# Second layer's experts: Silu and product of a chunk ahead of the preceding chunk's cast and subtraction, downs three chunks behind

## The chip, the cores and the metric

The kernel runs as one program on the 8 cores of one Trainium2 chip (two dies, cores 0 to 3 and 4 to 7). The metric is the device time in microseconds of the slowest core. Each core works on its own share of the tokens; two batches of 2048 tokens are split over four cores each, and from the second layer's attention on a core keeps only its own 512 tokens. In the stage that the change touches no core waits for another.

## The reference

Two layers of adaptive normalisation, attention and experts. What the change touches is the last stage, the experts of the second layer. Cut to that:

```python
h = _layernorm(x) * (1 + cb) + sb
x = x + gb * _L1_ffn_ref(h, router_w, w_gate, w_up, w_down)

def _L1_ffn_ref(x, router_w, w_gate, w_up, w_down):   # D = 128, D_FF = 512, 8 experts, top 2
    scores = softmax(xf @ router_w.T)
    topk_scores, topk_ids = top_k(scores, 2)
    topk_scores = topk_scores / topk_scores.sum(-1, keepdims=True)
    cw = (one_hot(topk_ids, 8) * topk_scores[..., None]).sum(1)
    def body(acc, inputs):
        wg, wu, wd, w = inputs
        h = silu(xf @ wg) * (xf @ wu)
        return acc + w[:, None] * (h @ wd), None
    out, _ = scan(body, zeros_like(xf), (w_gate, w_up, w_down, cw.T))
```

All eight experts are computed for every token and weighted with `cw`, which is zero outside the two chosen ones.

## The kernel before

The stage works on 8 experts (E1) of 4 chunks (FC) of 128 hidden units, so 32 chunks (CHUNKS), numbered n = 4m + c for chunk c of expert m. Tokens (512, GW) lie along the free dimension. Every fp32 operand is split into a rounded part and the rest, so that each product takes three matmuls (rounded by rounded, rest by rounded, rounded by rest). For a chunk the engines do this:

- TensorE, `up(n)`: three matmuls into a gate bank and three into an up bank (line 1903). Two gate banks and three up banks go round.
- ScalarE, Silu of chunk n: reads the gate bank, writes SILU (line 920).
- VectorE, `hidden(n)`: product of the up bank and SILU into HS (line 1403).
- ScalarE, cast of chunk k: rounds HS into HPART[0] (line 915).
- VectorE, `second_half(k)`: HS minus HPART[0] into HPART[1], the rest (line 1397). This text calls it the subtraction.
- TensorE, `down(n)`: three matmuls of HPART into the expert's output bank (line 1914). Two output banks go round; HPART has four places (HALVED).
- VectorE, once for each expert: `shared_out(m)` multiplies the output bank with gate and share (line 1411), `accumulated(m)` adds it up (line 1419). This text calls them the weighting and the adding. The last expert's are done in halves behind the loop (lines 1443 and 1448).

Each engine carries out its own queue in order; the order is written out by hand in one loop for each engine, and semaphores join them. Before the change:

- TensorE at step n: `up(n)`, then `down(n - 2)` (DOWN_LAG is 2). At n = 2 the router's shares are turned between the two (`turn_shares`, line 1922).
- ScalarE at step n: cast of chunk n - 1 (HALVES_LAG is 1), then Silu of chunk n.
- VectorE at step n: subtraction of chunk n - 1, then, at every fourth step (n = 4m + 6), the weighting of expert m, then product of chunk n, then the adding of expert m.

The cast of chunk k waits for the product of chunk k, and for `down(k - 4)` because of HPART's four places. `down(n)` waits for the subtraction of chunk n. `up(n)` waits for the Silu of chunk n - 2 (gate bank) and for the product of chunk n - 3 (up bank). At steps 13 to 15 ScalarE also rounds the three weight matrices of the eighth expert (CAST_AT, line 926), after which GpSimd computes their rests (`rest_of_weights`, line 668).

Of the kernel before, what the change touches and what calls it, by code (L numbers as in the profile page):

```python
# [8 lines left out]
ACT = mybir.ActivationFunctionType  # L9
# [20 lines left out]
FC = FF // P  # L30
# [63 lines left out]

CHUNKS = E1 * FC
HALVES_LAG = 1
DOWN_LAG = 2
CAST_AT = range(13, 16)
WARM = 1


def weighted_at(n):


    m, c = divmod(n - HALVES_LAG - DOWN_LAG, FC)
    return m if c == FC - 1 and 0 <= m < E1 - 1 else None


# [34 lines left out]
def build(nc, d, out):  # L143
    with ExitStack() as ctx:
        def sem(name):
            return ctx.enter_context(nc.semaphore(name))
# [29 lines left out]
        EPS = sb("EPS", [P, 1])  # L176

        FIRST = sb("FIRST", [P, sum(n for _, n in FIRST_PARTS)])
        SCRATCH = sb("SCRATCH", [P, N])
        OE = sb("OE", [P, P])  # L180

        l0 = ExitStack()
        with l0:
# [26 lines left out]
            QUARTERS = sb0("QUARTERS", [P, E0])  # L210
            FOURS = sb0("FOURS", [P, P])
            SECOND = sb0("SECOND", [P, sum(n for _, n in SECOND_PARTS)])
            OROW = sb0("OROW", [P, P])
            REORDER = sb0("REORDER", [P, GROUPS, E0])
# [52 lines left out]
        HS, SILU = moe[:, 0:HIDDEN, :], moe[:, HIDDEN:, :]  # L267
# [150 lines left out]
        s_g = sem("s_g")  # L418
        s_u = sem("s_u")
        s_sg = sem("s_sg")  # L420
# [13 lines left out]
        s_hs = sem("s_hs")  # L434
# [62 lines left out]
        def gate_bank(n):  # L497
            return BANK[n % 2]

        def up_bank(n):  # L500
            return BANK[2 + n % 3]
# [182 lines left out]
        def _(act):  # L684
# [222 lines left out]
            act.activation(LEAD[:, :], LEAD[:, :], ACT.Tanh, scale=0.5).then_inc(s_pexp, 1)  # L907

            for n in range(CHUNKS + HALVES_LAG):
                k = n - HALVES_LAG  # L910
                if k >= 0:
                    act.wait_ge(s_hs, k + 1)
                    if k >= HALVED:
                        act.wait_ge(s_dn, k - HALVED + 1)
                    act.activation(HPART[0][:, k % HALVED, :], HS[:, k % HIDDEN, :], ACT.Copy).then_inc(s_hhi, 1)  # L915
                if n < CHUNKS:
                    if n >= 2:
                        act.wait_ge(s_hs, n - 1)
                    act.wait_ge(s_g, n + 1)
                    act.activation(SILU[:, n % 2, :], gate_bank(n), ACT.Silu).then_inc(s_sg, 1)  # L920

                if n in CAST_AT:
                    k = n - CAST_AT[0]
                    act.wait_ge(s_we[RING % 2], 48 * (RING // 2 + 1))
                    act.wait_ge(s_dn, FC)
                    i = act.activation(WPART[0][:, 0, k, :], WG[:, RING % 2, k, :], ACT.Copy)  # L926
                    if n == CAST_AT[-1]:
                        i.then_inc(s_whi, 1)

        @block.vector  # L930
        def _(dve):
# [430 lines left out]
            def best_places():  # L1362

                for t in range(OWN):
                    i = dve.max_index(WHICH[:, t, :], BEST[:, t, :], RL[:, t, :])
                i.then_inc(s_route, 1)
                dve.wait_ge(s_route, 3)
                dve.tensor_copy(WHICHF[:, :, :], WHICH[:, :, 0:2]).then_inc(s_route, 1)
                dve.wait_ge(s_route, 4)
                for k in range(2):  # L1370
                    i = dve.tensor_tensor(HOT[:, k, :, :], EIGHT[:, :].unsqueeze(1).to_broadcast([P, OWN, E1]),
                                          WHICHF[:, :, k:k + 1].to_broadcast([P, OWN, E1]), ALU.is_equal)
                i.then_inc(s_route, 1)

            def best_shares():

                dve.wait_ge(s_pexp, 1)
                dve.tensor_scalar(SHARE[:, 0, :], LEAD[:, :], 0.5, 0.5, ALU.mult, ALU.add)
                dve.tensor_scalar(SHARE[:, 1, :], LEAD[:, :], -0.5, 0.5, ALU.mult, ALU.add).then_inc(s_route, 1)
                dve.wait_ge(s_route, 6)  # L1380
                for k in range(2):
                    i = dve.tensor_tensor(HOT[:, k, :, :], HOT[:, k, :, :],
                                          SHARE[:, k, :].unsqueeze(2).to_broadcast([P, OWN, E1]), ALU.mult)
                i.then_inc(s_route, 1)
                dve.wait_ge(s_route, 7)
                dve.tensor_tensor(CW[:, :, :], HOT[:, 0, :, :], HOT[:, 1, :, :], ALU.add).then_inc(s_cw, 1)

            def shares_turned():

                dve.wait_ge(s_cwt, 1)  # L1390
                dve.tensor_copy(CWT[:, :], SHARE_BANK[0:E1, :]).then_inc(s_cwl, 1)

            def second_half(k):
                dve.wait_ge(s_hhi, k + 1)
                if k >= HALVED:
                    dve.wait_ge(s_dn, k - HALVED + 1)
                dve.tensor_tensor(HPART[1][:, k % HALVED, :], HS[:, k % HIDDEN, :], HPART[0][:, k % HALVED, :],  # L1397
                                  ALU.subtract).then_inc(s_hlo, 1)

            def hidden(n):  # L1400
                dve.wait_ge(s_u, n + 1)
                dve.wait_ge(s_sg, n + 1)
                dve.tensor_tensor(HS[:, n % HIDDEN, :], up_bank(n), SILU[:, n % 2, :], ALU.mult).then_inc(s_hs, 1)  # L1403

            def shared_out(m):

                dve.wait_ge(s_dn, FC * (m + 1))
                dve.wait_ge(s_cwb[m % 2], 16 * (m // 2 + 1))
                if m:
                    dve.wait_ge(s_acc, m)  # L1410
                dve.scalar_tensor_tensor(out=SHARED_OUT, in0=out_bank(m), scalar=MODC[:, 2:3], in1=CWB[:, m, :], op0=ALU.mult,
                                         op1=ALU.mult).then_inc(s_wt, 1)

            def accumulated(m):

                dve.wait_ge(s_wt, m + 1)
                if m == 0:
                    dve.wait_ge(s_xotc, 1)
                dve.tensor_tensor(ACC, SHARED_OUT, ACC if m else XOT[:, :], ALU.add).then_inc(s_acc, 1)

            best_experts()
            for n in range(CHUNKS + HALVES_LAG):
                m = weighted_at(n)
                if n >= HALVES_LAG:
                    second_half(n - HALVES_LAG)
                if m is not None:
                    shared_out(m)
                if n < CHUNKS:
                    hidden(n)
                if m is not None:  # L1430
                    accumulated(m)
                if n == 0:
                    best_places()
                elif n == 1:
                    best_shares()
                elif n == 2:
                    shares_turned()
# [13 lines left out]
        def _(pe):  # L1451
# [371 lines left out]
            def attend1(units):  # L1823

                pe.wait_ge(s_pm, units[-1] + 1)
                if units[0] == 0:

                    pe.wait_ge(s_ktc, GROUPS)
                q, tiles, _ = ALL_UNITS[units[0]]
                for n, kt in enumerate(tiles):  # L1830
                    w = width(kt)
                    for u in units:
                        for _, h, bank, at in blocks(u)[n]:
                            i = pe.matmul(BANK[6 + q][32 * h:32 * (h + 1), GW - w:GW], VQ[:, kt, QH * q + h, :],  # L1834
                                          PROB[:, u % 4, bank, at:at + w], start=(kt == 0), stop=(kt == LAST_TILE),
                                          skip_group_check=True)
                        if n == len(tiles) - 1:
                            i.then_inc(s_pv, 1)
# [68 lines left out]
            def down(n):  # L1907

                m, c = divmod(n, FC)
                pe.wait_ge(s_hlo, n + 1)  # L1910
                if m >= 2 and c == 0:
                    pe.wait_ge(s_wt, m - 1)
                for step, (w, f) in enumerate(((0, 0), (0, 1), (1, 0))):
                    i = pe.matmul(out_bank(m), WPART[w][:, m % RING, 2, P * c:P * (c + 1)], HPART[f][:, n % HALVED, :],  # L1914
                                  start=(c + step == 0), stop=(c == FC - 1 and step == 2))
                i.then_inc(s_dn, 1)


            def turn_shares():
                pe.wait_ge(s_cw, 1)  # L1920
                for t in range(OWN):
                    i = pe.transpose(SHARE_BANK[0:E1, P * t:P * (t + 1)], CW[:, t, :], IDENT[:, :])
                i.then_inc(s_cwt, 1)

            for n in range(CHUNKS + DOWN_LAG):
                if n < CHUNKS:
                    up(n)
                if n == 2:
                    turn_shares()
                if n >= DOWN_LAG:  # L1930
                    down(n - DOWN_LAG)

# [66 lines left out]
```

## Time and profile before

| what | value |
|---|---|
| median of 3 runs | 303.98 us |
| the runs | 302.59, 303.98, 305.21 us |
| span of the profiled execution, slowest core (0) | 299.9 us |
| spans of the eight cores | 295.9 to 299.9 us |
| busy: TensorE, VectorE, ScalarE, GpSimd | 240.9, 202.3, 153.8, 90.2 us |

The span runs from the first to the last instruction of the slowest core; the page lists no separate time for the profiled execution, and what lies around the span (4.1 us between it and the median) is taken as it is. The stage that the change touches goes on core 0 from 221.8 us to the end. In timelines a row is one instruction or several merged ones: start, length, engine, line, operation, output and inputs, and in brackets the idle time ahead of it with what ended it. A row's length for several matmuls includes the drain of the last one, so that the next row can begin before it ends.

### The profile page before, as it was taken

The numbers are of one execution on the slowest core, as the hardware profiler recorded it, in microseconds if no ns is written. First come the engines' busy times: TensorE is split into PE (matmuls) and PEld (weight loads), VectorE is DVE, ScalarE is ACT, GpSimd is POOL, SyncE is SP. The second block draws the span as 40 slices with busy tenths as digits, with TensorE's granted clock in tenths as the row PEclk, the third lists the DMA queues.
The fourth block names the chain that finished last, engine by engine and source line by source line (L and its number), as shares of the span: only waits on it lengthen the run. The fifth ranks groups of instructions, "written<-read, shape, count | busy, mean of one in ns | idle before, by whom it ended". The sixth has DMA issues, their size and how long they took to land.

```text
span 299.9 us, 5012 instructions; the slowest of 8 cores (295.9 to 299.9 us)
## 1 busy us (share of the span) xinstructions
PE 240.9 (80%) x1742; PEld 158.7 (53%) x1742; DVE 202.3 (67%) x638; ACT 153.8 (51%) x286; POOL 90.2 (30%) x105
## 2 busy tenths in 40 slices
PE   1477999999977889707687788787888999999982
PEld 0245755644432458605576623232466888677761
DVE  3897978596364330498765776889458777777774
ACT  4453457246424402025658789698335547545451
POOL 6457154643220520133220036676530000500000
PEclk9995999999996999955555599799979999999997
DMA  5999900025059900170000003453300540000001
GB/s 141 332 333 347 309 31 1 2 68 213 0 204 323 312 4 4 27 201 3 0 0 1 2 0 109 141 176 107 105 0 4 156 124 3 1 0 0 2 0 35
DMA packets 9432, 28.67 MB, mean 96 GB/s; under 512 B 1144, under 2 KB 3768, under 8 KB 8384
## 3 DMA queue, kind: packets, MB, share of 16 engines
q1 hardware_dynamic: 9408, 28.36, 29.3%
q8 instruction: 14, 0.23, 0.3%
q14 instruction: 10, 0.08, 0.1%
HBM read 28.08 MB, written 0.28 MB: 95 GB/s over the span
## 4 chain that ended last, share of the span: by engine, by line
PE 42%; DVE 30%; ACT 11%; POOL 6%; issue 5%; DMA 3%; SPq 1%; DVEq 0%; ACTq 0%; POOLq 0%
PE pair L1903 6%; PE pair L1577 5%; PE pair L1588 5%; DVE STATS L955 4%; PE pair L1914 4%; DVE PROB L1403 4%; DVE PROB L1300 3%; POOL RSTD L579 3%; ACT HPART L915 3%; ACT PROB L890 3%; DVE HPART L1397 3%; PE pair L1732 2%; PE pair L1716 2%; DVE MV L964 2%; DMA WG<-in_wd 2%
## 5 line engine op out<-in xcount | busy, mean ns | idle before, releaser
L668 POOL TENSOR_TENSOR WPART<-WG,WPART 128x512 fp32r<-128x512 f32 x24 | 30.9, 1316 | 68.4 <-ACT WPART L926 36.0
L1903 PE MATMUL pair<-FTPART,WPART 128*128 128x512 f32 x192 | 50.2, 400 | 0.4 <-DVE RL L1354 0.4
L579 POOL TENSOR_TENSOR RSTD<-VAR,HALF 128x4 f32<-128x4 f32 x25 | 26.4, 1055 | 64.8 <-DVE VAR L969 64.5
L1903 PEld LDWEIGHTS pair<-FTPART,WPART 128*128 128x128 f32 x192 | 37.1, 194 | 8.5 <-issue 0.4
L915 ACT ACTIVATE HPART<-PROB 128x512 fp32r<-128x512 f32 x32 | 20.3, 634 | 32.8 <-DVE PROB L1403 32.8
L890 ACT ACTIVATE PROB<-pair 128x1024 f32<-128x1024 f32 x34 | 32.1, 1035 | 6.0 <-PE pair L1834 4.4
L1397 DVE TENSOR_TENSOR HPART<-PROB,HPART 128x512 fp32r<-128x512 f32 x32 | 23.3, 729 | 16.2 <-ACT HPART L915 15.4
L1914 PE MATMUL pair<-HPART,WPART 128*128 128x512 f32 x96 | 27.9, 399 | 3.7 <-DVE HPART L1397 3.6
L1300 DVE TENSOR_TENSOR PROB<-PROB,MASK 128x128 f32<-128x128 f32 (+1 forms) x34 | 21.5, 657 | 6.7 <-ACT PROB L890 6.4
L1834 PE MATMUL pair<-PROB,VQ 128*32 128x512 f32 (+15 forms) x256 | 19.3, 416 | 6.8 <-DVE PROB L1300 6.7
L1403 DVE TENSOR_TENSOR PROB<-pair,PROB 128x512 f32<-128x512 f32 x32 | 21.9, 683 | 2.6 <-PE pair L1903 2.5
L1914 PEld LDWEIGHTS pair<-HPART,WPART 128*128 128x128 f32 x96 | 17.3, 188 | 9.9 <-DVE HPART L1397 6.7
L920 ACT ACTIVATE PROB<-pair 128x512 f32<-128x512 f32 x32 | 18.7, 584 | 1.1 <-PE pair L1903 1.1
L1769 PE MATMUL pair<-WQKV,FT 128*128 128x128 f32 x32 | 12.0, 480 | 5.3 <-ACT FT L837 3.3
L1834 PEld LDWEIGHTS pair<-PROB,VQ 128*32 128x32 f32 x256 | 6.7, 112 | 17.6 <-DVE PROB L1300 10.9
L1577 PE MATMUL pair<-LATE,SECOND 128*128 128x512 f32 x32 | 15.4, 612 | 0.0
L691 ACT ACTIVATE ZA<-H,SHIFT,RSTD 128x128 f32<-128x128 f32 x16 | 6.6, 480 | 17.1 <-POOL SHIFT L587 17.1
L1588 PE MATMUL pair<-LATE,SECOND 128*128 128x512 f32 x32 | 14.4, 592 | 0.0
L750 ACT ACTIVATE LATE<-pair,FIRST 128x512 f32<-128x512 f32 x16 | 11.0, 687 | 5.9 <-PE pair L1577 5.7
L1819 PE MATMUL pair<-SCRATCH,KPAIR 64*128 64x512 bf16 (+15 forms) x128 | 12.6, 300 | 1.4 <-ACT PROB L890 1.1
L1755 PE MATMUL pair<-IDENT,ZA 128*128 128x128 f32 x16 | 4.4, 429 | 10.2 <-ACT ZA L691 10.2
L832 ACT ACTIVATE KQS<-NKQ 128x768 bf16<-128x768 f32 (+1 forms) x16 | 8.7, 592 | 6.2 <-DVE NKQ L1234 5.1
(250 smaller groups left out, 457.8 us busy)
## 6 DMA issues: line engine op xcount, KB each, us to landing
W<-in_w SPq DMA_DIRECT2D x4, 2048.0 KB, 22.5
LATE<-in_w SPq DMA_DIRECT2D x4, 2048.0 KB, 10.0
WG<-in_wg SPq DMA_DIRECT2D x8, 256.0 KB, 3.3
WG<-in_wu SPq DMA_DIRECT2D x8, 256.0 KB, 3.6
WG<-in_wd SPq DMA_DIRECT2D x8, 256.0 KB, 4.8
VQ<-shares SPq DMA_DIRECT2D x8, 256.0 KB, 3.4
X<-in_x SPq DMA_DIRECT2D x4, 256.0 KB, 7.4
SECOND<-in_second SPq DMA_DIRECT2D x1, 656.0 KB, 9.9
```

The source lines that it names most:

```text
L579: rstd = pool.tensor_tensor(RSTD[:, g, :], VAR[:, g, :], HALF[:, :], ALU.pow)
L668: i = pool.tensor_tensor(WPART[1][:, m % RING, k, :], WG[:, m % 2, k, :], WPART[0][:, m % RING, k, :], ALU.subtract)
L890: act.activation(PROB[:, u % 4], PAIRS[u % 3][:, :, :], ACT.Exp, scale=SIM_SCALE).then_inc(s_p, 1)
L915: act.activation(HPART[0][:, k % HALVED, :], HS[:, k % HIDDEN, :], ACT.Copy).then_inc(s_hhi, 1)
L1300: dve.tensor_tensor(first, first, mask, ALU.mult).then_inc(s_pm, 1)
L1397: dve.tensor_tensor(HPART[1][:, k % HALVED, :], HS[:, k % HIDDEN, :], HPART[0][:, k % HALVED, :], ALU.subtract).then_inc(s_hlo, 1)
L1403: dve.tensor_tensor(HS[:, n % HIDDEN, :], up_bank(n), SILU[:, n % 2, :], ALU.mult).then_inc(s_hs, 1)
L1577: pe.matmul(BANK[2 + c % 2], F1W[:, P * c:P * (c + 1)], XNT[:, GW * g:GW * (g + 1)], start=True, stop=True).then_inc(s_f1, 1)
L1588: i = pe.matmul(ffn_bank(g), F2W[:, c, :], GH[:, g % 2, c, :], start=(c == 0), stop=(c == FC - 1))
L1834: i = pe.matmul(BANK[6 + q][32 * h:32 * (h + 1), GW - w:GW], VQ[:, kt, QH * q + h, :], PROB[:, u % 4, bank, at:at + w], start=(kt == 0), s ...
L1903: i = pe.matmul(bank, WPART[w][:, m % RING, k, P * c:P * (c + 1)], FTPART[f][:, :], start=(step == 0), stop=(step == 2))
L1914: i = pe.matmul(out_bank(m), WPART[w][:, m % RING, 2, P * c:P * (c + 1)], HPART[f][:, n % HALVED, :], start=(c + step == 0), stop=(c == FC ...
```

## The change

It swaps two orders, lengthens one lag, and moves the weighting and the adding:

- ScalarE at step n: Silu of chunk n first, then the cast of chunk n - 1.
- VectorE at step n: product of chunk n first, then subtraction of chunk n - 1, then the weighting of expert m at n = 4m + 6 (the same step number as before, now behind the product), and the adding of expert m two steps later, at n = 4m + 8.
- TensorE at step n: `up(n)`, then `down(n - 3)`.

No instruction is added or removed, and no buffer changes its size.

```diff
-DOWN_LAG = 2
+DOWN_LAG = 3
...
-def weighted_at(n):
-    m, c = divmod(n - HALVES_LAG - DOWN_LAG, FC)
+def routed_at(n, lag):
+    m, c = divmod(n - lag, FC)
     return m if c == FC - 1 and 0 <= m < E1 - 1 else None
...
             for n in range(CHUNKS + HALVES_LAG):
+                if n < CHUNKS:
+                    if n >= 2:
+                        act.wait_ge(s_hs, n - 1)
+                    act.wait_ge(s_g, n + 1)
+                    act.activation(SILU[:, n % 2, :], gate_bank(n), ACT.Silu).then_inc(s_sg, 1)
                 k = n - HALVES_LAG
                 if k >= 0:
                     act.wait_ge(s_hs, k + 1)
                     if k >= HALVED:
                         act.wait_ge(s_dn, k - HALVED + 1)
                     act.activation(HPART[0][:, k % HALVED, :], HS[:, k % HIDDEN, :], ACT.Copy).then_inc(s_hhi, 1)
-                if n < CHUNKS:
-                    if n >= 2:
-                        act.wait_ge(s_hs, n - 1)
-                    act.wait_ge(s_g, n + 1)
-                    act.activation(SILU[:, n % 2, :], gate_bank(n), ACT.Silu).then_inc(s_sg, 1)
...
             best_experts()
             for n in range(CHUNKS + HALVES_LAG):
-                m = weighted_at(n)
+                if n < CHUNKS:
+                    hidden(n)
                 if n >= HALVES_LAG:
                     second_half(n - HALVES_LAG)
-                if m is not None:
+                if (m := routed_at(n, DOWN_LAG)) is not None:
                     shared_out(m)
-                if n < CHUNKS:
-                    hidden(n)
-                if m is not None:
+                if (m := routed_at(n, DOWN_LAG + 2)) is not None:
                     accumulated(m)
```

## Rows read from the trace of the kernel before

**Rows 1.** The spans by core: span and mean granted TensorE clock.
```profile
core 0: 299.9 us, clock 0.881
```

**Rows 2.** Timeline of TensorE on core 0, from the turned shares to the last down.
```profile
228.48 0.60 PE L1922 MATMUL pair<-IDENT,CW 128*8 128x128 f32 x4 [0.77 <-DVE CW L1386]
...
229.62 1.53 PE L1903 MATMUL pair<-FTPART,WPART 128*128 128x512 f32 x6
230.99 0.84 PE L1914 MATMUL pair<-HPART,WPART 128*128 128x512 f32 x3
231.67 1.52 PE L1903 MATMUL pair<-FTPART,WPART 128*128 128x512 f32 x6
...
256.15 1.52 PE L1903 MATMUL pair<-FTPART,WPART 128*128 128x512 f32 x6
...
289.40 1.52 PE L1903 MATMUL pair<-FTPART,WPART 128*128 128x512 f32 x6
...
293.11 0.96 PE L1914 MATMUL pair<-HPART,WPART 128*128 128x512 f32 x3 [1.51 <-DVE HPART L1397]
295.10 0.96 PE L1914 MATMUL pair<-HPART,WPART 128*128 128x512 f32 x3 [1.02 <-DVE HPART L1397]
```

**Rows 3.** Timeline of VectorE on core 0: products of chunks 4, 6, 30, 31, and the end.
```profile
233.31 0.69 DVE L1403 TENSOR_TENSOR PROB<-pair,PROB 128x512 f32<-128x512 f32 x1
...
238.01 0.68 DVE L1403 TENSOR_TENSOR PROB<-pair,PROB 128x512 f32<-128x512 f32 x1
...
290.99 0.68 DVE L1403 TENSOR_TENSOR PROB<-pair,PROB 128x512 f32<-128x512 f32 x1
...
292.97 0.68 DVE L1403 TENSOR_TENSOR PROB<-pair,PROB 128x512 f32<-128x512 f32 x1
...
296.10 0.88 DVE L1443 SCALAR_TENSOR_TENSOR SCRATCH<-pair,MODC,VQ 128x256 f32<-128x256 f32 x2 [1.06 <-PE pair L1914]
```

**Rows 4.** The chain that ended last, from 230 us on: start, length, what.
```profile
248.65 0.68 DVE PROB L1403
...
249.35 0.64 ACT HPART L915
...
250.02 0.52 DVE HPART L1397
...
250.64 0.68 DVE PROB L1403
```

**Rows 5.** Groups by line and shape, 225 to 300 us: busy, mean; idle before.
```profile
L1397 DVE TENSOR_TENSOR HPART<-PROB,HPART 128x512 fp32r<-128x512 f32 x32 | 23.3, 729 | 16.2 <-ACT HPART L915 15.4
L1403 DVE TENSOR_TENSOR PROB<-pair,PROB 128x512 f32<-128x512 f32 x32 | 21.9, 683 | 2.6 <-PE pair L1903 2.5 <-ACT PROB L920 0.2
L915 ACT ACTIVATE HPART<-PROB 128x512 fp32r<-128x512 f32 x32 | 20.3, 634 | 32.8 <-DVE PROB L1403 32.8
L920 ACT ACTIVATE PROB<-pair 128x512 f32<-128x512 f32 x31 | 18.1, 583 | 0.2 <-PE pair L1903 0.2
L1411 DVE SCALAR_TENSOR_TENSOR SCRATCH<-pair,MODC,VQ 128x512 f32<-128x512 f32 x7 | 5.2, 745 | 0.0
...
L1419 DVE TENSOR_TENSOR SCRATCH<-SCRATCH 128x512 f32<-128x512 f32 x6 | 4.1, 681 | 0.0
```

**Rows 6.** Timeline of GpSimd on core 0 in the stage: its only entry.
```profile
257.71 4.25 POOL L668 TENSOR_TENSOR WPART<-WG,WPART 128x512 fp32r<-128x512 f32 x3 [36.00 <-ACT WPART L926]
```

**Rows 7.** Timeline of VectorE on core 0: the subtractions beside that entry.
```profile
258.66 0.90 DVE L1397 TENSOR_TENSOR HPART<-PROB,HPART 128x512 fp32r<-128x512 f32 x1 [0.70 <-ACT HPART L915]
...
260.86 1.65 DVE L1397 TENSOR_TENSOR HPART<-PROB,HPART 128x512 fp32r<-128x512 f32 x1 [0.70 <-ACT HPART L915]
```

**Rows 8.** Busy time by stretch, core 0: engines in turn, granted clock, DMA.
```profile
230.00:240.00 10.00, 10.00 (x46) 8.28 (x45) 7.52 (x12) 5.74 (x10) 0.00 (x0) 1.00 0.41 121
```

**Rows 9.** Core 5's last down in its timeline, and its stretch.
```profile
291.09 1.65 PE L1914 MATMUL pair<-HPART,WPART 128*128 128x512 f32 x3 [1.03 <-DVE HPART L1397]
```
```profile
291.00:292.00 1.00, 0.91 (x2) 0.81 (x3) 0.04 (x1) 0.00 (x0) 0.00 (x0) 0.50 0.00 0
```

## The prediction

> **What bounds the kernel now.** I read the spans by core first: the slowest core is the one whose rows I use, span 299.9 us [rows 1]. The median of the runs is 303.98, so 4.1 us lie around a span; I keep that offset and apply the sum to the median. The other cores show the same stalls at the same places of the stage, so a gain there is a gain on each.
>
> Next the chain of waits. Up to about 240 us it runs through TensorE, ups and downs in turn. From there on it reads product, cast, subtraction, product: 248.65, 249.35, 250.02, 250.64 [rows 4]. One chunk costs that ring 1.99 us. The ring exists because each queue puts the old chunk first: the cast of chunk n - 1 needs the product of n - 1, the subtraction needs the cast, and the product of n stands behind the subtraction in VectorE's queue.
>
> Then TensorE's timeline. From `up(4)` at 231.67 to `up(16)` at 256.15 it runs without a gap: 24.48 us for 12 steps, 2.04 us each; an `up` is 1.37 (229.62 to 230.99) and a `down` 0.68 (230.99 to 231.67) [rows 2]. So the ring (1.99) is just quicker than TensorE, except that every fourth step adds a weighting to it, and VectorE falls behind. The products show it: chunk 6 at 238.01, chunk 30 at 290.99, 52.98 us for 24 chunks [rows 3], where TensorE needs 24 x 2.04 = 48.96. TensorE hides this as long as its lag lasts, then waits, and worst at the end: 1.51 and 1.02 us idle ahead of the last two downs, each on a subtraction [rows 2].
>
> Last the groups by line: no engine but TensorE is full. For four chunks VectorE has 4 x (0.683 + 0.729) + 0.745 + 0.681 = 7.07 us and ScalarE 4 x (0.634 + 0.583) = 4.87 us [rows 5], against 8.16 us of TensorE. The stage is bound by a dependency, not by an engine.
>
> **The change part by part.**
>
> *Swapped orders.* With Silu and product first, the product of n needs only `up(n)` and Silu n; the cast and the subtraction of n - 1 run behind it. That ring [rows 4] is cut: nothing in chunk n's product waits for chunk n - 1's cast. No instruction is added, so VectorE still has 7.07 us of work in 8.16 and follows TensorE with gaps. When may a product start? In the part where VectorE was still waiting for TensorE, chunk 4's product began 233.31 - 231.67 = 1.64 us after its `up` began [rows 2, 3]. I use 1.64 for every chunk.
>
> *Downs three behind.* The subtraction of n - 1 now ends some 1.64 + 0.68 + 0.73 = 3.05 us after `up(n)` began. The `down` that needs it follows `up(n + 2)`, at 2 x 2.04 + 1.37 = 5.45. The slack is 2.4 us for each down; TensorE should not wait for VectorE at all. HPART's four places stay: the cast of n - 1 needs `down(n - 5)`, which TensorE issues two steps ahead of `up(n)`, and the cast stands behind the Silu of n, which itself waited for `up(n)`'s gate. So that wait cannot end last, and costs nothing.
>
> *Weighting and adding.* The weighting of expert m needs `down(4m + 3)`, which TensorE now issues right behind `up(4m + 6)`, in the same step as the weighting. VectorE comes to it 1.64 + 0.68 + 0.73 = 3.05 after that `up` began; the `down` ends at 1.37 + 0.68 plus the same delivery of 0.27 (1.64 - 1.37), 2.32. Covered by 0.7 us. Behind it in VectorE's queue stands only the next product, due at 2.04 + 1.64 = 3.68, and the weighting ends at 3.80: that product is up to 0.1 us late, with nobody waiting for it that soon. The adding goes two steps on, into a step without a weighting; the next weighting, which needs it, comes two steps later. No DMA is issued by these steps, and SP's and GpSimd's queues are untouched.
>
> *Head.* Turning the shares waits for VectorE's share work (0.77 us idle) [rows 2]. Ahead of that VectorE still has products 0 and 1 and one subtraction, only in another order, so I leave it where it is. Then `up(3)`, `down(0)` run in exchanged order, and both are done at 230.99 as before. Before, `down(1)` came next and `up(4)` at 231.67; now `up(4)` starts at 230.99.
>
> *The loop.* `up(31)` starts at 230.99 + 27 x 2.04 = 286.07 instead of 289.40 [rows 2]. Its product starts at 287.71 instead of 292.97 [rows 3], 5.26 us earlier. As parts: VectorE's slower pace over 24 chunks 52.98 - 48.96 = 4.02; product 6 came at 238.01 though `up(6)` (235.75, two steps behind `up(4)`) allowed 237.39, 0.62; one `down` fewer ahead of `up(31)`, 0.68; less 0.06, because the last product followed at 1.98 instead of 2.04. Sum 5.26. Inside the 4.02 are 1.17 us which two subtractions lost beside GpSimd's weight rests (0.90 + 1.65 against 0.69 each) [rows 6, 7].
>
> *Tail.* From the last product to the last weighting it took 296.10 - 292.97 = 3.13 us [rows 3]: product, cast, subtraction, `down(31)`. That chain is the same now. One more `down` has to fit in: 28, 29, 30 follow `up(31)`, which ends at 287.44, and are done at 289.48, while `down(31)` can start at 287.71 + 2.13 (292.97 to 295.10) = 289.84 [rows 2, 3]. Cover 0.36 us; if it were gone, its lack would be paid as it is. Subtraction 30 runs beside cast 31 and is done first. The last adding (0.68) falls under `down(31)` (0.96). So the end moves by 5.26 too: span 294.6, and 303.98 - 5.3 = 298.7.
>
> *GpSimd's rests.* The one cost that I can't read off. Three GpSimd instructions take 4.25 us [rows 6], and two of VectorE's subtractions beside them cost 0.21 and 0.96 more [rows 7], while the products did not. GpSimd starts behind ScalarE's third weight cast of step 15: `up(15)` begins at 230.99 + 11 x 2.04 = 253.4, Silu, cast and weight cast follow, so about 256.3 to 260.5. There the subtraction of chunk 15 (about 257.7), the adding of expert 2 (258.4), which also has all its operands in SBUF, and the subtraction of chunk 16 (259.8) would lie. Bounds: zero (all miss it) to 3 x 0.96 = 2.9 us of delay for VectorE. The slack of a down is 2.4, so 0 to 0.5 us would reach TensorE. I take 0, nearest to the mean price of 0.6 an instruction, 1.8 for three. The Trainium skill (SBUF — State Buffer, "Who interferes with whom") says that a VectorE instruction with two SBUF inputs contends with a GpSimd instruction that reads SBUF, and that one with at most one SBUF input does not; the trace agrees as far as it goes [rows 7], and by it the adding does count as the third.
>
> **The rivals.**
>
> *The rests show through.* VectorE falls back beside GpSimd and cannot make it up before a down needs its subtraction, because the weighting of expert 3 follows at step 18. For it: 1.17 us were lost there before. Against it: the slack of 2.4 us. Price 0.5 to 1.2: up to 299.9.
>
> *The ring is not what sets the pace.* If the loop keeps its 52.98 us for some other reason, for instance that ScalarE's cast, now behind a Silu which waits for the gate, still ends last ahead of every subtraction and VectorE idles there, only the lag and the better start remain: 0.68 + 0.62 = 1.3, giving 302.7. For it: VectorE's largest idle time (15.4 us) is on the cast [rows 5]. Against it: the cast of n - 1 would need only product n - 1, one whole step old.
>
> *Slower: the clock.* The change takes away TensorE's pauses on all eight cores. If the granted clock drops to the lower level in the loop, three matmuls take 1.65 us instead of 0.96, as in core 5's last down at clock 0.50, after two idle gaps [rows 2, 9]: 0.69 more, 2.07 for the nine of a step. From 2.5 such steps on the gain is gone, from 4 on the kernel is slower by over 1%; five give 298.7 + 10.4 = 309.1. Against it: in 230 to 240 us the kernel before is already 10.00 of 10.00 busy at clock 1.00 [rows 8], and so on to 257. The Trainium skill (TensorE: Matmul & The Clock Gate, Part 1) has a rule on this side: a current limit lowers the clock of a whole die once three of its cores run dense matmuls. By it this stretch should have run slower already; the trace does not agree [rows 8].
>
> **How the numbers follow.** Forecast 80%; rests 9%; ring 7%; clock 4%. The runs before reach 1.4 us below and 1.2 above their median; with the 0 to 1.2 us of the rests that makes 297.3 to 301.1. A measurement of this kernel can tell about 1%, so faster needs less than 300.9: forecast and rests nearly always, 0.87. Within 1%: the ring and a little of the others, 0.09. Slower: 0.04.
>
> **What would show it.** TensorE without a gap from `up(3)` to `down(30)`, `up(31)` near 286.1 (seen from the same head), and one gap of some 0.4 us ahead of `down(31)`; VectorE's idle time moving from the cast to TensorE's ups; the chain running through lines 1903 and 1914 up to 287 us. A stall of a down on a subtraction between 257 and 265 us would be the rests; a period of 8.6 us for four products would refute the cut ring; a clock below 1.00 would be the third rival.

## The result and the profile after

The changed kernel takes 298.26 us (median of 4 runs, 297.79 to 299.33) against 303.63 us of the kernel before (4 runs): a ratio of 0.9841, with a 95% interval from 0.9809 to 0.9873. The forecast was 298.7 us. Below, two executions of e10_both and one of the kernel before took 3 to 6% longer, with cores of one die at a lower granted clock; medians and ratios leave them out.

The profiled execution of the changed kernel has its slowest core on the other die, core 4:

```profile
core 4: 297.6 us, clock 0.891
```

That execution took 299.33 us, so 1.7 us lie around its span. If as much lies around the span of the kernel before, its profiled execution [rows 1] took some 301.6 us and was quicker than its median, and most (2.4 us) of the 4.1 us that the prediction kept as an offset is that. The difference of medians does not hang on it.

TensorE's timeline on core 4: turned shares, `up(3)`, `up(4)`, `up(16)`, `up(31)`, and the last four downs as one row (line 1902 is `up`, 1913 `down`; compare [rows 2]):

```profile
231.39 0.60 PE L1921 MATMUL pair<-IDENT,CW 128*8 128x128 f32 x4 [0.43 <-DVE CW L1386]
231.75 1.64 PE L1902 MATMUL pair<-FTPART,WPART 128*128 128x512 f32 x6
...
233.92 1.53 PE L1902 MATMUL pair<-FTPART,WPART 128*128 128x512 f32 x6
...
258.40 1.52 PE L1902 MATMUL pair<-FTPART,WPART 128*128 128x512 f32 x6
...
289.00 1.52 PE L1902 MATMUL pair<-FTPART,WPART 128*128 128x512 f32 x6
290.36 3.39 PE L1913 MATMUL pair<-HPART,WPART 128*128 128x512 f32 x12
```

No row between them carries an idle time. From `up(4)` to `up(31)` it is 55.08 us for 27 steps, 2.04 each. The last row hides two short waits, which the section on the prediction takes up. VectorE's products 1, 4, 6, 30, 31 and the last weighting on the same core (compare [rows 3]):

```profile
229.34 0.69 DVE L1403 TENSOR_TENSOR PROB<-pair,PROB 128x512 f32<-128x512 f32 x1 [0.79 <-PE pair L1902]
...
235.56 0.69 DVE L1403 TENSOR_TENSOR PROB<-pair,PROB 128x512 f32<-128x512 f32 x1 [0.78 <-ACT PROB L914]
...
239.64 0.69 DVE L1403 TENSOR_TENSOR PROB<-pair,PROB 128x512 f32<-128x512 f32 x1 [0.75 <-ACT PROB L914]
...
288.60 0.69 DVE L1403 TENSOR_TENSOR PROB<-pair,PROB 128x512 f32<-128x512 f32 x1 [0.75 <-ACT PROB L914]
...
290.64 0.69 DVE L1403 TENSOR_TENSOR PROB<-pair,PROB 128x512 f32<-128x512 f32 x1
...
293.79 0.88 DVE L1442 SCALAR_TENSOR_TENSOR SCRATCH<-pair,MODC,VQ 128x256 f32<-128x256 f32 x2 [0.46 <-PE pair L1913]
```

Products 6 to 30 now take 48.96 us instead of 52.98. A product starts 1.64 us after its `up` (235.56 - 233.92, and 290.64 - 289.00), as assumed. VectorE's waits have moved, which the groups by line of 220 to 300 us show (lines 914 and 920 are now Silu and cast; compare [rows 5]): the subtraction, which had waited 15.4 us for the cast, waits for nothing; the Silu waits for TensorE, and the product for the Silu and, in the head, for TensorE.

```profile
L1397 DVE TENSOR_TENSOR HPART<-PROB,HPART 128x512 fp32r<-128x512 f32 x32 | 22.7, 710 | 0.1
L1403 DVE TENSOR_TENSOR PROB<-pair,PROB 128x512 f32<-128x512 f32 x32 | 22.1, 690 | 14.7 <-ACT PROB L914 9.8 <-PE pair L1902 3.6
...
L914 ACT ACTIVATE PROB<-pair 128x512 f32<-128x512 f32 x32 | 19.1, 598 | 29.0 <-PE pair L1902 29.0
```

Most of what follows is measured by the **stage**: from the start of the turned shares to the start of the last weighting, both on the slowest core of a profiled execution. Before it is 296.10 - 228.48 = 67.62 us [rows 2, 3], after 293.79 - 231.39 = 62.40 us. It is free of what happens ahead of it, and in the changed kernel all eight cores lie between 62.37 and 62.40. Kernels for which no ratio is given below were executed once.

### The profile page after: what moved, and what is told of

Read it like the earlier page. It is cut to its first block, busy times and chain, and to the rows that moved or that the text cites. A ratio compares the mean times of both kernels' runs of the same rounds, so it can differ in the third digit from the quotient of the medians.

```text
span 297.6 us, 5012 instructions; the slowest of 8 cores (292.5 to 297.6 us)
## 1 busy us (share of the span) xinstructions
PE 241.3 (81%) x1742; PEld 160.7 (54%) x1742; DVE 204.2 (69%) x638; ACT 153.5 (52%) x286; POOL 90.5 (30%) x105
## 4 chain that ended last, share of the span: by engine, by line
PE 54%; DVE 21%; POOL 7%; ACT 6%; DMA 6%; issue 3%; SPq 1%; DVEq 0%; POOLq 0%; ACTq 0%
PE pair L1902 15%; PE pair L1913 7%; PE pair L1576 5%; PE pair L1587 5%; DVE STATS L955 4%; DMA WG<-in_wd 4%; POOL RSTD L579 3%; POOL WPART L668 3%; PE pair L1731 2%; PE pair L1715 2%; DVE MV L964 2%; DMA X<-in_x 2%; DVE PROB L1300 2%; PE pair L1678 2%; ACT KQS L832 2%
## 5 line engine op out<-in xcount | busy, mean ns | idle before, releaser
L1902 PE MATMUL pair<-FTPART,WPART 128*128 128x512 f32 x192 | 51.4, 407 | 0.4 <-DVE RL L1354 0.4
L1902 PEld LDWEIGHTS pair<-FTPART,WPART 128*128 128x128 f32 x192 | 37.9, 198 | 8.6 <-issue 0.4
L1913 PE MATMUL pair<-HPART,WPART 128*128 128x512 f32 x96 | 26.9, 392 | 0.1
L1397 DVE TENSOR_TENSOR HPART<-PROB,HPART 128x512 fp32r<-128x512 f32 x32 | 22.7, 710 | 0.1
L1913 PEld LDWEIGHTS pair<-HPART,WPART 128*128 128x128 f32 x96 | 17.9, 188 | 4.4 <-DVE HPART L1397 0.8
L1576 PE MATMUL pair<-LATE,SECOND 128*128 128x512 f32 x32 | 15.4, 612 | 0.0
L955 DVE BATCH_NORM_STATS2 STATS<-X 128x6 f32<-128x128 f32 x48 | 10.4, 280 | 3.0 <-DMA X<-in_x 2.2
```

The lines of the kernel that those rows point to most:

```text
L955: i = dve.bn_stats(STATS[:, g, t, :], src(t))
L1576: pe.matmul(BANK[2 + c % 2], F1W[:, P * c:P * (c + 1)], XNT[:, GW * g:GW * (g + 1)], start=True, stop=True).then_inc(s_f1, 1)
L1902: i = pe.matmul(bank, WPART[w][:, m % RING, k, P * c:P * (c + 1)], FTPART[f][:, :], start=(step == 0), stop=(step == 2))
```

## The experiments

Three things changed together: the swapped orders, the lag, and the places of weighting and adding. The theory of the prediction (A) is that the swap takes the pace from the ring and the lag gives one down and cover. Its rivals are that the lag alone carries the gain (B), or the moved weighting alone (C), with the adding moved along. Seven kernels, with the one before, make all eight combinations but for where exactly a weighting stands:

| swap | weighting moved | lag | stage, us | kernel |
|---|---|---|---|---|
| no | no | 2 | 67.62 | before |
| no | no | 3 | 67.36 | e2_lag3_only |
| no | yes | 2 | 63.98 | e3_weighting_only |
| no | yes | 3 | 63.30 | e11_weighting_lag3 |
| yes | no | 2 | 65.31 | e9_swap_only |
| yes | no | 3 | 63.40 | e4_weighting_back |
| yes | yes | 2 | 64.54 | e1_lag2 |
| yes | yes | 3 | 62.40 | changed kernel |

**The lag taken back (e1_lag2).**

```diff
 (changed kernel)
-DOWN_LAG = 3
+DOWN_LAG = 2
```

> The changed kernel with the downs two chunks behind again. The measure is the stage: from the turned shares (line 1922 of the kernel before) to the last weighting, 67.62 us before and 62.40 after on the profiled core. Theory A (either remedy takes the pace from the ring; the lag adds one down, 0.68 us, and the cover for GpSimd's rests): up(31) 0.68 later, and the subtractions beside GpSimd have only 0.36 us of slack, so 0.5 to 1.5 us of stall between 258 and 266 us; stage 63.6 to 64.6, time 1.2 to 2.2 us above the changed kernel. Theory B (the longer lag carries the gain): stage 67 to 67.7, time as before.

Measured: 64.54 us; time ratio to the kernel before 0.9911 (0.9879 to 0.9943). So about 1% of the time, the larger half of the gain, stays without the longer lag, and the other part goes. TensorE's timeline shows the predicted stall, behind a subtraction that VectorE's timeline shows stretched:

```profile
258.94 1.52 PE L1902 MATMUL pair<-FTPART,WPART 128*128 128x512 f32 x6
261.25 0.96 PE L1913 MATMUL pair<-HPART,WPART 128*128 128x512 f32 x3 [0.79 <-DVE HPART L1397]
262.06 1.53 PE L1902 MATMUL pair<-FTPART,WPART 128*128 128x512 f32 x6
```
```profile
260.02 1.18 DVE L1397 TENSOR_TENSOR HPART<-PROB,HPART 128x512 fp32r<-128x512 f32 x1
```

**The lag alone (e2_lag3_only).**

```diff
 (kernel before)
-DOWN_LAG = 2
+DOWN_LAG = 3
```

> The kernel before with only the lag lengthened to three; the weighting moves one step with it, at its old place ahead of the product. Theory A: the ring keeps its 8.63 us for four chunks, products 6 to 30 take some 53 us, and what TensorE gains is given back ahead of the last downs; stage 67.0 to 67.7, time that of before within 1%. Theory B: stage 62.4 to 64, time within 1% of the changed kernel.

Measured: 67.36 us; ratio 1.0017 (0.9988 to 1.0046). B falls. TensorE runs ahead for one chunk more, then meets the same ring, and pays ahead of the last downs (TensorE's timeline; compare the last two of [rows 2]):

```profile
292.43 0.96 PE L1914 MATMUL pair<-HPART,WPART 128*128 128x512 f32 x3 [1.02 <-DVE HPART L1397]
295.08 0.96 PE L1914 MATMUL pair<-HPART,WPART 128*128 128x512 f32 x3 [1.69 <-DVE HPART L1397]
```

**The weighting alone, with the adding (e3_weighting_only).**

```diff
 (kernel before)
                 if n >= HALVES_LAG:
                     second_half(n - HALVES_LAG)
-                if m is not None:
-                    shared_out(m)
                 if n < CHUNKS:
                     hidden(n)
                 if m is not None:
-                    accumulated(m)
+                    shared_out(m)
+                if n >= 2 and (m := weighted_at(n - 2)) is not None:
+                    accumulated(m)
```

> The kernel before with only the weighting put behind the product and the adding two steps on; old order of cast and Silu, subtraction and product, lag two. Theory C (the ring of 1.99 us is by itself quicker than TensorE's 2.04, and only the 0.74 us of the weighting inside it made it slower; out of the ring it lies in VectorE's wait for the cast): products at TensorE's pace, GpSimd's 1.2 us hardly made up, stage 63.4 to 64.5. Theory A in the narrow form of the prediction (the gain needs the swapped orders): stage 67 to 67.7, time as before.

Measured: 63.98 us; ratio 0.9862 (0.9824 to 0.9899). This is C's number: without the swap and without the lag, 3.64 of the 5.22 us. VectorE's timeline (core 4) shows how: product, weighting, subtraction, product.

```profile
239.50 0.69 DVE L1403 TENSOR_TENSOR PROB<-pair,PROB 128x512 f32<-128x512 f32 x1
240.10 0.74 DVE L1411 SCALAR_TENSOR_TENSOR SCRATCH<-pair,MODC,VQ 128x512 f32<-128x512 f32 x1
240.89 0.69 DVE L1397 TENSOR_TENSOR HPART<-PROB,HPART 128x512 fp32r<-128x512 f32 x1
241.53 0.69 DVE L1403 TENSOR_TENSOR PROB<-pair,PROB 128x512 f32<-128x512 f32 x1
```

The weighting lies where VectorE had stood waiting for the cast (0.70 us idle in other steps), and the next product comes 2.03 us after the last, at TensorE's pace. The ring is still there; it is no longer than a TensorE step once nothing else stands in it. That the weighting's move counts and not the adding's, the kernel before shows on core 0: from product 5 over the weighting to product 6 (238.01 [rows 3]) it is 2.66 us, from product 6 over the adding to product 7 it is 1.99, because the adding already lay in the wait for the cast.

```profile
235.35 0.69 DVE L1403 TENSOR_TENSOR PROB<-pair,PROB 128x512 f32<-128x512 f32 x1
...
237.35 0.75 DVE L1411 SCALAR_TENSOR_TENSOR SCRATCH<-pair,MODC,VQ 128x512 f32<-128x512 f32 x1
...
240.00 0.68 DVE L1403 TENSOR_TENSOR PROB<-pair,PROB 128x512 f32<-128x512 f32 x1
```

**Swap and lag, the weighting back at its old place (e4_weighting_back).**

```diff
 (changed kernel)
+                m = routed_at(n, DOWN_LAG)
+                if m is not None:
+                    shared_out(m)
                 if n < CHUNKS:
                     hidden(n)
+                if m is not None:
+                    accumulated(m)
                 if n >= HALVES_LAG:
                     second_half(n - HALVES_LAG)
-                if (m := routed_at(n, DOWN_LAG)) is not None:
-                    shared_out(m)
-                if (m := routed_at(n, DOWN_LAG + 2)) is not None:
-                    accumulated(m)
```

> The changed kernel with the weighting back ahead of the product and the adding directly behind it; swapped orders and lag three stay. The weighting then waits for the down that TensorE issues behind the same step's up, so product 4m + 6 comes 1.4 us later and the following ones catch up. Theory A: TensorE's slack of 2.4 us takes that but for up to 1 us beside GpSimd, and product 31 is late by some 1.2 us, so stage 63 to 64.5. Theory C (the weighting's place is what counts): stage 66 or more.

Measured: 63.40 us; ratio 0.986 (0.982 to 0.9899). So A holds too, without the moved weighting: 4.22 of the 5.22 us. In the loop TensorE doesn't stall at all; the last product comes 1.0 us late and the tail with it. So there are two remedies, each enough for most of the gain, and the change has both.

**The swap alone (e9_swap_only).**

```diff
 (kernel before, ScalarE's Silu ahead of its cast as in the change)
-                if n >= HALVES_LAG:
-                    second_half(n - HALVES_LAG)
                 if m is not None:
                     shared_out(m)
                 if n < CHUNKS:
                     hidden(n)
                 if m is not None:
                     accumulated(m)
+                if n >= HALVES_LAG:
+                    second_half(n - HALVES_LAG)
```

> The kernel before with the two orders swapped alone: Silu ahead of the cast, product ahead of the subtraction; weighting at its old step ahead of the product, adding behind it, lag two. If the swap frees the loop of the ring whatever stands beside it: 63.5 to 64.6 as with the moved weighting. By the account of slack (a down then has only 0.36 us of it, the weighting and the adding put the subtraction of every fourth step 0.6 us back): a stall of 0.2 to 0.3 us at each of seven weightings and about 0.8 beside GpSimd, stage 65.3 to 66.5.

Measured: 65.31 us, the lower edge of what the account of slack gave. That account is borne out in kind: with lag two a down needs its subtraction 0.36 us after it is done (2.04 + 1.37 - 3.05, in the prediction's terms), and every weighting costs TensorE a little. In TensorE's timeline (core 3) the downs behind two successive weightings lie 8.48 us apart, where four steps of 2.04 make 8.16; the six weightings ahead of the last `up` cost 0.32 us each, the rests some 0.3 instead of the 0.8 expected.

```profile
239.52 0.96 PE L1914 MATMUL pair<-HPART,WPART 128*128 128x512 f32 x3
...
248.00 0.96 PE L1914 MATMUL pair<-HPART,WPART 128*128 128x512 f32 x3
```

**The change without the swap (e11_weighting_lag3).**

```diff
 (e3_weighting_only)
-DOWN_LAG = 2
+DOWN_LAG = 3
-                if n >= 2 and (m := weighted_at(n - 2)) is not None:
+                if n >= 1 and (m := weighted_at(n - 1)) is not None:
```

> Old orders, weighting behind the product and adding one step on, lag three: the change without the swap. Stage 63.98 us with lag two, 62.40 for the whole change. If the lag gives its one down whatever the order, and the ring of 1.99 us (against 2.04) cannot make up what it loses beside GpSimd: 63.2 to 63.5. If the swap does nothing once the weighting has moved: 62.4. If the lag needs the swap: 64.0.

Measured: 63.30 us. The lag gives its one down (0.68) here as well. What the swap adds to the other two, 0.9 us, is VectorE's power to catch up. VectorE's timeline (core 7; products 15, 17 and 31) has it 1.57 us behind the 2.04 us pace at product 17, beside GpSimd. From there it goes on at 1.99 us a step, so 0.05 is made up in each, and product 31 is still 0.93 late.

```profile
256.15 0.69 DVE L1403 TENSOR_TENSOR PROB<-pair,PROB 128x512 f32<-128x512 f32 x1
...
261.80 0.68 DVE L1403 TENSOR_TENSOR PROB<-pair,PROB 128x512 f32<-128x512 f32 x1
...
289.72 0.69 DVE L1403 TENSOR_TENSOR PROB<-pair,PROB 128x512 f32<-128x512 f32 x1
```

The cut ring made up 1.8 us in three steps (products 17 to 20, shown further down).

**GpSimd's rests**, computed for 16 of 512 columns only, in the kernel before (e5_before_short_rests), in the changed one (e6_after_short_rests), and in the changed one with lag two (e8_lag2_short_rests); the other columns of the eighth expert's rests are left out:

```diff
+                some = slice(0, FF if m < RING else 16)
                 for k in range(3):
-                    i = pool.tensor_tensor(WPART[1][:, m % RING, k, :], WG[:, m % 2, k, :], WPART[0][:, m % RING, k, :],
+                    i = pool.tensor_tensor(WPART[1][:, m % RING, k, some], WG[:, m % 2, k, some], WPART[0][:, m % RING, k, some],
                                            ALU.subtract)
```

> The kernel before, but GpSimd computes the rests of the eighth expert for 16 of 512 columns of each matrix only; the other columns keep the first expert's rests. Stage 67.62 us before. If the two long subtractions (0.90 and 1.65 us) are the price of GpSimd's 4.25 us: they take 0.7 us each and the stage falls by 1.2, to 66.4. If the long ones come from something else: 67.6.

> The changed kernel with the same cut: rests of the eighth expert for 16 of 512 columns only. Stage 62.40 us with all of them, with one subtraction and one adding of 1.60 and 1.77 us. If the slack of 2.4 us hides them: the long instructions go, the stage stays at 62.3 to 62.5. If a part shows through: 61.4 to 62.2.

> The changed kernel with the downs two chunks behind (stage 64.55) and the same cut of the rests. If the third chunk of lag is what covers GpSimd: the stall of 0.79 us at 258 us goes, stage 63.6 to 63.9, what is left above 62.40 being one down (0.68) and some 0.4 to 0.7 in the tail. If not: 64.5.

Measured: in the kernel before the long subtractions go (all under 0.75 us), and the last product comes 63.29 to 63.38 us after the turned shares instead of 64.49 [rows 2, 3], 1.1 to 1.2 earlier. The stage itself is 66.44 us on the best core and up to 67.19 on others, because the last down took up to 1.65 us there instead of 0.97, as on core 5 before at clock 0.50 [rows 9]. In the changed kernel the stage is 62.36 to 62.40 on all cores: hidden entirely. With lag two it is 63.47 instead of 64.54, and the stall of 0.79 us is gone, so the third chunk of lag is the cover for the rests. It is a little under the 63.6 that was expected: what is left above 62.40 is one down (0.68) and 0.4 in the tail.

**The downs' matmuls reordered (e7_split_down).**

```diff
 (changed kernel)
-                pe.wait_ge(s_hlo, n + 1)
+                pe.wait_ge(s_hhi, n + 1)
...
-                for step, (w, f) in enumerate(((0, 0), (0, 1), (1, 0))):
+                for step, (w, f) in enumerate(((0, 0), (1, 0), (0, 1))):
+                    if f == 1:
+                        pe.wait_ge(s_hlo, n + 1)
```

> The changed kernel with each down's three matmuls in the order rounded by rounded, rest of the weights by rounded, rounded by rest of the hidden part, the first two waiting only for the cast, the third for the subtraction. In the loop nothing waits, so nothing changes there; in the tail down(30) and the first two matmuls of down(31) no longer wait for a subtraction. If the tail is the chain cast, subtraction, down: stage 61.8 to 62.1. If TensorE's own queue of four downs sets it: 62.3 to 62.4. If a wait inside a group of matmuls costs something each: over 62.5.

Measured: 62.06 to 62.08 us on all cores. The last four downs take 2.92 us together instead of 3.39 (TensorE's timeline):

```profile
286.90 2.92 PE L1915 MATMUL pair<-HPART,WPART 128*128 128x512 f32 x12
```

**A better version** (e10_both): that, and the shares turned one step later.

```diff
 (TensorE)
-                if n == 2:
+                if n == 3:
                     turn_shares()
 (VectorE)
-                elif n == 2:
+                elif n == 3:
                     shares_turned()
```

> The changed kernel with the downs' matmuls reordered (stage 62.07 instead of 62.40) and the shares turned one step later, at n = 3 on TensorE and VectorE. TensorE waited for the shares between up(2) and up(3) in the changed kernel, since product 1 now stands ahead of the share work and waits for up(1). From up(0) to the last weighting the changed kernel takes 69.06 us on six of eight cores; if that wait goes without another in its place, 67.8 to 68.3, and the time falls by some 1 us, 0.3%, below the changed kernel's. If the weighting of expert 0 then waits for its shares: over 68.8.

Measured: 295.5 us median, ratio to the kernel before 0.9785 (0.975 to 0.9821), against 0.9841 for the change as it was made. The intervals touch; the traces tell them apart. From `up(0)` to the last weighting it is 67.74 to 67.85 us on six cores instead of 69.04 to 69.08, of which 0.33 is the tail's; on the other two it is 68.56 and 68.73 instead of 69.92 and 69.95. TensorE comes to the shares without a wait (its timeline, core 0; compare the first of [rows 2]):

```profile
222.07 7.22 PE L1902 MATMUL pair<-FTPART,WPART 128*128 128x512 f32 x24 [0.38 <-DVE RL L1354]
229.12 0.60 PE L1923 MATMUL pair<-IDENT,CW 128*8 128x128 f32 x4
```

**One more warming matmul (e12_both_warm2).**

```diff
-WARM = 1
+WARM = 2
```

> As the preceding kernel, with two warming matmuls ahead of the router instead of one. On most cores the granted clock falls to its lower level during the first three ups (18 matmuls in 5.97 us instead of 4.34). If the second matmul keeps the clock up: from up(0) to the last weighting 66.2 to 66.8 us on most cores. If it only lies in the way: as without it, or 0.2 us later up to up(0).

Measured: ratio 0.9765 (0.9739 to 0.979), not to be told from the preceding kernel; from `up(0)` to the last weighting 67.68 to 69.08 us, no core near 66.5. The clock falls in the first ups all the same (0.59 and 0.55 in 222 to 226 us on core 5). A matmul more in that gap doesn't hold it.

## Why the prediction was right, and where a step missed

- **What bounds the stage, and the loop's sum.** Right in its terms: the stage is 5.22 us shorter against 5.26; 48.96 us for 24 products, 1.64 from `up` to product, 55.08 us for 27 steps, all as worked out. The range and the sign held. That the medians differ by 5.37 us, so near to the 5.3 foretold, is in part luck: the interval of the ratio is 1 us wide to each side, and the sum knows nothing of the loss in the head below, 0.88 us on the slowest core.
- **The cause of the sum was told too narrowly.** "That ring is cut: nothing in chunk n's product waits for chunk n - 1's cast" is true of the change, and was given as what brings the loop to TensorE's pace. The same text had the ring at 1.99 us against 2.04, with only the weighting in it making VectorE fall behind. Moving the weighting alone brings 3.64 us, swap with lag 4.22, the whole 5.22; the gains overlap, and no part of the change has a gain of its own to be added up: the lag is worth 0.26 us alone and 2.14 beside the other two. The swap with the moved weighting but lag two (64.54) is even worse than the moved weighting alone (63.98).
- **The slack of 2.4 us.** Right: no down in the loop waits. The rests cost 0.91 and 1.08 us more in two instructions, 1.99, where 1.8 in three was taken; the third, subtraction 16, came through at 0.68. GpSimd's entry and VectorE's row of instructions beside and behind it (compare [rows 6, 7]):

```profile
259.01 4.38 POOL L668 TENSOR_TENSOR WPART<-WG,WPART 128x512 fp32r<-128x512 f32 x3 [35.47 <-ACT WPART L926]
```
```profile
260.65 1.60 DVE L1397 TENSOR_TENSOR HPART<-PROB,HPART 128x512 fp32r<-128x512 f32 x1
262.17 1.77 DVE L1419 TENSOR_TENSOR SCRATCH<-SCRATCH 128x512 f32<-128x512 f32 x1
263.87 0.68 DVE L1403 TENSOR_TENSOR PROB<-pair,PROB 128x512 f32<-128x512 f32 x1
...
268.20 0.69 DVE L1403 TENSOR_TENSOR PROB<-pair,PROB 128x512 f32<-128x512 f32 x1
```

  Product 17 starts at 263.87, 1.8 us behind its pace (239.64 + 11 x 2.04 = 262.08); product 20 at 268.20 is back on it (268.20). That the adding, with both inputs in SBUF, is hit and the products, with one in PSUM, are not, is what the Trainium skill says (SBUF — State Buffer, "Who interferes with whom"); here 1.77 us against 0.68.
- **The tail.** Its length was right (3.15 us, 3.13 foretold); what was said inside it was not. The forecast was one gap of 0.4 us ahead of `down(31)`; the chain of waits has its subtraction ahead of the last six matmuls, `down(30)` and `down(31)`:

```profile
289.16 1.36 PE pair L1902 x6
290.52 0.69 PE pair L1913 x3
291.22 0.03 issue
291.25 0.69 DVE HPART L1397
291.94 0.04 issue
291.99 1.78 PE pair L1913 x6
```

  `down(30)` needs subtraction 30, which behind product 31 is late; the prediction had that subtraction "done first" and took `down(30)` to run straight behind `down(29)`. The weight loads of the two downs (PEld) show both waits:

```profile
291.98 0.53 PEld L1913 LDWEIGHTS pair<-HPART,WPART 128*128 128x128 f32 x3 [0.53 <-DVE HPART L1397]
292.77 0.53 PEld L1913 LDWEIGHTS pair<-HPART,WPART 128*128 128x128 f32 x3 [0.27 <-DVE HPART L1397]
```

  The first cost next to nothing, because `down(31)` still waits for its own subtraction, 2.13 us after product 31 (290.64) as foretold.
- **The head.** "So I leave it where it is" missed. On core 0 before, turned shares came 6.67 us after `up(0)`; on five other cores 5.4 to 6.1. After it is 6.67 on six cores and 7.55 on two, the slowest among them. Product 1 now stands ahead of subtraction 0 and of the share work, and waits for `up(1)` (0.79 us at 229.34 above), which runs at the lower clock there (granted clock 0.50 in 226 to 228 us, core 4); on core 0 before, subtraction 0 stood in that time and product 1 did not wait. The order is not all of it, for the two cores at 7.55 also had longer ups: their first 18 matmuls took 6.89 and 7.12 us against 5.71 to 5.99 on the others. Two cores of e3, with the old order and 7.02 and 7.13 us for these matmuls, turned the shares after 6.94 and 6.97. So on such cores I estimate 0.6 us for the order; the other 0.3 goes with the longer ups. From `up(0)` to the last weighting the gain is 4.0 to 5.3 us by core, not 5.3 on each. Turning the shares a step later (e10_both against e7_split_down, 68.73 to 68.75 us on most cores) gains 0.9 us.
- **The rivals.** The clock stayed at its higher level through the loop, with no pause on TensorE (granted clock 1.00 on all eight cores from 240 to 288 us; 260 to 270 us on core 4 as a row, compare [rows 8]):

```profile
260.00:270.00 10.00, 10.00 (x46) 8.29 (x45) 9.96 (x13) 5.51 (x10) 3.39 (x3) 1.00 0.00 0
```

  So the third rival did not come about in this stage. The rule of the Trainium skill beside it (TensorE: Matmul & The Clock Gate, Part 1), by which a die with three cores at dense matmuls is slowed, the trace does not bear out here either, at clock 1.00 on all eight. The ring did set the pace, with the weighting in it (e3 and e4), and the rests did not show through (e6).

## What to carry to other kernels

When several queues form a ring that is a little quicker than the bounding engine, look first for what a queue does inside the ring without belonging to it, and move that into the wait; here one instruction in every fourth step, moved with the adding out of its way, was worth 3.6 of 67.6 us. Putting the new item ahead of the old one in a queue makes every hand-over one step later, so lengthen the lag of the consumer with it: alone the swap brought 2.3 us, with the lag 4.2. Work out the first and the last steps one instruction at a time, each consumer of each result, since what fills a gap in the loop may be what filled another one at the head.

## What the runs showed of the hardware

- A short pause can cost more than itself at the end of a kernel: with the lag alone, three of eight cores had a stage of 68.0 us instead of 67.4, their last down running at the lower clock level (1.65 us instead of 0.96; granted clock 0.50 in 294 to 295 us on core 0), as on core 5 before [rows 9], after pauses of 1.0 and 1.7 us on TensorE. The other five cores had the same pauses and kept the higher level. The changed kernel, whose downs follow without such pauses, shows no core of this kind.
- A wait of TensorE costs more than the idle time that a timeline shows. The stall of 0.79 us beside the rests (lag two) cost the stage 1.07 us (64.54 against 63.47). In the rows of e1_lag2 the down would have followed its `up` after 1.36 us, at 260.30; it came at 261.25, 0.95 later, as the idle time is counted only from the end of the `up`'s drain. The next `up` then followed 0.81 us behind that down instead of 0.68. Together that is 1.08.
- The warming matmuls ahead of the ups did not decide the clock in them: the same kernel has cores whose first 18 matmuls take 4.34 us (core 1 before) and 5.97 us (core 5 before). What decides it stays open.
